# Four places for the bf16 parts in the projections, the first head's rows loaded inside them, and the second layer's weights loaded during the first MLP

### What does this kernel compute?

```python
# block 0
h = _ln(x) * (1 + sc_msa) + sh_msa
qkv = h @ w_qkv + b_qkv                        # windows of 128 tokens, shifted by 64
scores = jnp.einsum('bnqhd,bnkhd->bnhqk', q, k) / jnp.sqrt(D)
x = x + (softmax(scores) @ v @ w_so + b_so) * g_msa
...
top_s, top_i = jax.lax.top_k(scores, TOPK)     # cross-attention, 1601 keys
...
x = x + (silu(a) * b @ w_m2 + b_m2) * g_mlp    # a, b = halves of h @ w_m1 + b_m1
# block 1: softmax attention over 2048 keys, then over 1601 keys with a mask, then
h = gelu(xm3 @ fc1_w + fc1_b)
x = x + gate_ff * (h @ fc2_w + fc2_b)
```

### What does the change do?

The bf16 parts get four places, two in `work` and two in a part of `scratch`; each has a semaphore of its own, and job j waits for the puts of job j-4. After the puts of job 11 of 16 are issued, SyncE waits for the puts of jobs 0 to 7 and issues the loads of the first head's rows (of the first two heads for the window attention), on the same queue and ahead of the puts of jobs 12 to 15. The attentions leave these loads out. SyncE issues the five weights of the second layer at the start of the first MLP; the stage between the blocks issues only the two MLP weights and waits for the five.

```diff
-        part_b = work[:, 4 * QC:7 * QC].bitcast(BF16).rearrange("p (s t n) -> p s t n", s=2, t=3)
+        part_b01 = work[:, 4 * QC:7 * QC].bitcast(BF16).rearrange("p (s t n) -> p s t n", s=2, t=3)
+        part_b23 = scratch[:, 12 * QC:15 * QC].bitcast(BF16).rearrange("p (s t n) -> p s t n", s=2, t=3)
+        part_b = [part_b01[:, 0], part_b01[:, 1], part_b23[:, 0], part_b23[:, 1]]
...
-        project_sems = [sem(f"project_{n}") for n in ("psum", "f32", "p1", "step", "split", "put0", "put1", "v_ps", "v_ok")]
-
-        def project(r, v0, q_w, q_col, kv_src, kv_n, k_w, k_col, v_w, v_row):
+        project_sems = [sem(f"project_{n}") for n in ("psum", "f32", "p1", "step", "split", "put0", "put1", "put2", "put3", "v_ps", "v_ok")]
+
+        def project(r, v0, q_w, q_col, kv_src, kv_n, k_w, k_col, v_w, v_row, first_rows):
...
-                        wait(act, put[j % 2], 48 * ((j0 + j) // 2))
-                        act.activation(part_b[:, j % 2, 0, 0:n], ps[:, j % 4, 0:n], ACT.Identity, bias=bias, scale=scale
+                        wait(act, put[j % 4], 48 * ((j0 + j) // 4))
+                        act.activation(part_b[j % 4][:, 0, 0:n], ps[:, j % 4, 0:n], ACT.Identity, bias=bias, scale=scale
                                        ).then_inc(p1_ok, 1)
...
                         rows = dst[blk * P:(blk + 1) * P, :, c0:c0 + n]
-                        part = part_b[:, j % 2, :, 0:n]
+                        part = part_b[j % 4][:, :, 0:n]
                         if dst is q_dram:
-                            sp.dma_start(rows[:, 0:1, :], part[:, 2:3, :]).then_inc(put[j % 2], 16)
-                            sp.dma_start(rows[:, 1:6:4, :], part[:, 1:2, :].to_broadcast([P, 2, n])).then_inc(put[j % 2], 16)
-                            sp.dma_start(rows[:, 2:5, :], part[:, 0:1, :].to_broadcast([P, 3, n])).then_inc(put[j % 2], 16)
+                            sp.dma_start(rows[:, 0:1, :], part[:, 2:3, :]).then_inc(put[j % 4], 16)
+                            sp.dma_start(rows[:, 1:6:4, :], part[:, 1:2, :].to_broadcast([P, 2, n])).then_inc(put[j % 4], 16)
+                            sp.dma_start(rows[:, 2:5, :], part[:, 0:1, :].to_broadcast([P, 3, n])).then_inc(put[j % 4], 16)
                         else:
-                            sp.dma_start(rows[:, 0:3, :], part[:, 0:3, :]).then_inc(put[j % 2], 16)
-                            sp.dma_start(rows[:, 3:5, :], part[:, 0:2, :]).then_inc(put[j % 2], 16)
-                            sp.dma_start(rows[:, 5:6, :], part[:, 0:1, :]).then_inc(put[j % 2], 16)
-                    for s in range(2):
-                        sp.wait_ge(put[s], 48 * ((j0 + len(jobs)) // 2))
+                            sp.dma_start(rows[:, 0:3, :], part[:, 0:3, :]).then_inc(put[j % 4], 16)
+                            sp.dma_start(rows[:, 3:5, :], part[:, 0:2, :]).then_inc(put[j % 4], 16)
+                            sp.dma_start(rows[:, 5:6, :], part[:, 0:1, :]).then_inc(put[j % 4], 16)
+                        if j == len(jobs) - 5:
+                            for s in range(4):
+                                sp.wait_ge(put[s], 48 * ((j0 + len(jobs) // 2) // 4))
+                            first_rows(sp)
+                    for s in range(4):
+                        sp.wait_ge(put[s], 48 * ((j0 + len(jobs)) // 4))
...
-                    head_rows(sp, 0, 0)
-                    head_rows(sp, 1, 1)
                     head_rows(sp, 2, 2)
                     head_rows(sp, 3, 3)
...
-                    load_short(sp, 0, 0, nk, loaded)
-                    load_stack(sp, 0, 0, nk, loaded)
...
-                    load_stack(sp, 0, 0, nk, loaded)
...
+                if gated:
+                    @block.sync
+                    def _(sp):
+                        load_second(sp)
...
-            sp.dma_start(w_fc1, kpn("L1_xcond_fc1_w")).then_inc(up_loaded, 16)
-            sp.dma_start(w_down, kpn("L1_xcond_fc2_w")).then_inc(up_loaded, 16)
 
         def second_weights():
 
             with nc.Block() as block:
                 @block.sync
                 def _(sp):
-                    load_second(sp)
+                    sp.dma_start(w_fc1, kpn("L1_xcond_fc1_w")).then_inc(up_loaded, 16)
+                    sp.dma_start(w_down, kpn("L1_xcond_fc2_w")).then_inc(up_loaded, 16)
                     sp.wait_ge(w_loaded, 80)
 
+
+        def row_sems(pfx, n):
+            return [stage_sem(f"{pfx}_loaded{i}") for i in range(n)]
+
+        def rows_of(nk, loaded, short=False, heads=1):
+            def load(sp):
+                for h in range(heads):
+                    if short:
+                        load_short(sp, h, h, nk, loaded)
+                    load_stack(sp, h, h, nk, loaded)
+            return load
...
+        loaded = row_sems("win", 4)
         project(0, 0, block_of(w_qkv, 0), col("L0_xcond_b_qkv"), hT, TOK, block_of(w_qkv, C), col("L0_xcond_b_qkv") + 2,
-                all_of(w_qkv, 2 * C), "v0")
-        window_attention("win")
+                all_of(w_qkv, 2 * C), "v0", rows_of(TOK, loaded, heads=2))
+        window_attention("win", loaded)
...
```

More of the change, by code:

```diff
@@ L437, in project @@
             tiles = -(-kv_n // P)
-            psum_ok, f32_ok, p1_ok, step, split_ok, put0, put1, v_ps, v_ok = project_sems
-            put = [put0, put1]
+            psum_ok, f32_ok, p1_ok, step, split_ok, put0, put1, put2, put3, v_ps, v_ok = project_sems
+            put = [put0, put1, put2, put3]
             j0 = r * len(jobs)
@@ L485, in _ @@
                             s = j % 2
+                            part = part_b[j % 4]
                             dve.wait_ge(f32_ok, j0 + j + 1)
                             dve.wait_ge(p1_ok, j0 + j + 1)
-                            nc.vector.tensor_tensor(part_rest[:, s, 0:n], part_f32[:, s, 0:n], part_b[:, s, 0, 0:n],
+                            nc.vector.tensor_tensor(part_rest[:, s, 0:n], part_f32[:, s, 0:n], part[:, 0, 0:n],
                                                     ALU.subtract).then_inc(step, 1)
                             dve.wait_ge(step, 2 * (j0 + j) + 1)
-                            nc.vector.tensor_copy(part_b[:, s, 1, 0:n], part_rest[:, s, 0:n]).then_inc(step, 1)
+                            nc.vector.tensor_copy(part[:, 1, 0:n], part_rest[:, s, 0:n]).then_inc(step, 1)
                             dve.wait_ge(step, 2 * (j0 + j) + 2)
-                            nc.vector.tensor_tensor(part_b[:, s, 2, 0:n], part_rest[:, s, 0:n], part_b[:, s, 1, 0:n],
+                            nc.vector.tensor_tensor(part[:, 2, 0:n], part_rest[:, s, 0:n], part[:, 1, 0:n],
                                                     ALU.subtract).then_inc(split_ok, 1)
@@ L550, in split_max, with window_attention @@
                 split_step(dve, n, i, step, base, done)
-        def window_attention(pfx):
-            (loaded0, loaded1, loaded2, loaded3, rows_ok, v_ready, a_ready, step, parts_ok, mT_ok, mT_out, mrow_in, st_ok, p_ok, pv_ok, acc_out,
+        def window_attention(pfx, loaded):
+            (rows_ok, v_ready, a_ready, step, parts_ok, mT_ok, mT_out, mrow_in, st_ok, p_ok, pv_ok, acc_out,
              o_ps, o_read, o_step) = (stage_sem(f"{pfx}_{n}") for n in (
-                 "loaded0", "loaded1", "loaded2", "loaded3", "rows", "v_ready", "a_ready", "step", "parts", "mT", "mT_out", "mrow_in", "st", "p", "pv", "acc_out",
+                 "rows", "v_ready", "a_ready", "step", "parts", "mT", "mT_out", "mrow_in", "st", "p", "pv", "acc_out",
                   "o_ps", "o_read", "o_step"))
-            loaded = [loaded0, loaded1, loaded2, loaded3]
             q_at = [q_stack[:, 0, :], q_stack[:, 1, :], q_more[:, 0, :], q_more[:, 1, :]]
@@ L737, in _, with attention @@
                     finish(H - 1)
-        def attention(pfx, nk, mask=False):
+        def attention(pfx, nk, loaded, mask=False):
             KB = -(-nk // P)
@@ L752, in attention @@
             B_BANKS = (4, 5, 7)
-            (loaded0, loaded1, v_ready, a_ready, a_read, neg_ok, part_ok, parts_ok, mrow_in, st_ok, p_ok, pv_ok, acc_out,
+            (v_ready, a_ready, a_read, neg_ok, part_ok, parts_ok, mrow_in, st_ok, p_ok, pv_ok, acc_out,
              o_ps, o_read, inverse, o_step) = (stage_sem(f"{pfx}_{n}") for n in (
-                 "loaded0", "loaded1", "v_ready", "a_ready", "a_read", "neg", "part", "parts", "mrow_in", "st", "p", "pv",
+                 "v_ready", "a_ready", "a_read", "neg", "part", "parts", "mrow_in", "st", "p", "pv",
                  "acc_out", "o_ps", "o_read", "inverse", "o_step"))
-            loaded = [loaded0, loaded1]
             if mask:
@@ L1022, in _, with topk_attention @@
                     finish(H - 1, 1, NQC - 1)
-        def topk_attention(pfx):
+        def topk_attention(pfx, loaded):
             nk = CTX
@@ L1031, in topk_attention @@
             MC = 2 * QT
-            (loaded0, loaded1, v_ready, a_ready, scanned, copied, t_step, m_step, parts_ok, mT_ok, mT_out, mrow_in, thr_ok, marks_d,
```

(19 more changed lines are left out.)

### Where does the old version spend its time?

How to read it: one execution, slowest core, us unless ns; L and a number is a source line. 1 busy time by engine, 2 the same in 40 slices (tenths; PEclk the granted TensorE clock), 3 DMA queues, 4 the chain that set the end, 5 groups by cost and what they waited for, 6 DMA issues and landing times. The chain is left out here.

```text
span 3828.9 us, 68401 instructions
## 1 busy us (share of the span) xinstructions
PE 3220.9 (84%) x18645; PEld 1334.2 (35%) x18646; DVE 2769.0 (72%) x8967; ACT 2350.7 (61%) x3716; POOL 312.5 (8%) x1081
## 2 busy tenths in 40 slices
PE   5675788878888788837976999999986999999989
PEld 5453333333333333315541222222233222222246
DVE  3565999899989999834246888888865777777731
ACT  1343888787887788811124777777752677777731
POOL 1110000000000000001000000000010000000011
PEclk8887898898989999968987999999997999999989
DMA  3623000000000000000033111111104111111100
GB/s 132 194 64 125 16 9 9 9 10 16 10 9 9 17 9 9 2 5 33 1 114 91 30 30 29 29 29 29 30 1 131 35 32 26 26 26 28 25 1 22
DMA packets 128333, 139.13 MB, mean 36 GB/s; under 512 B 49988, under 2 KB 108208, under 8 KB 127509
## 3 DMA queue, kind: packets, MB, share of 16 engines
q1 hardware_dynamic: 122869, 129.87, 12.0%
q10 hardware_dynamic: 5152, 5.71, 0.5%
HBM read 85.30 MB, written 49.69 MB: 35 GB/s over the span
## 5 line engine op out<-in xcount | busy, mean ns | idle before, releaser
L975 DVE TENSOR_REDUCE part_max<-ps 128x1 f32<-128x1024 f32 (+1 forms) x1024 | 1103.0, 1104 | 313.5 <-PE ps L874 310.3
L949 ACT ACTIVATE work<-ps 128x512 f32<-128x512 f32 (+1 forms) x1856 | 1017.2, 597 | 347.9 <-PE ps L886 296.8
L886 PE MATMUL ps<-q_stack,k_stack 99*128 99x512 bf16 (+1 forms) x1856 | 659.2, 390 | 7.3 <-ACT work L949 5.6
L1293 ACT ACTIVATE work<-ps 128x512 f32<-128x512 f32 (+1 forms) x832 | 465.3, 600 | 196.6 <-PE ps L1191 195.8
L899 PE MATMUL ps<-work,v_head 128*32 128x512 f32 (+1 forms) x3712 | 534.6, 607 | 5.6 <-ACT work L949 3.7
L874 PE MATMUL ps<-k_short,q_short 49*128 49x512 bf16 (+1 forms) x2048 | 425.1, 388 | 64.7 <-DMA k_stack<-k_rows 51.7
L1188 PE MATMUL ps<-q_stack,k_stack 99*128 99x512 bf16 (+1 forms) x832 | 347.0, 417 | 128.7 <-ACT work L1293 119.5
L1353 DVE MAX8 w_cross<-scratch 128x8 f32<-128x80 f32 (+1 forms) x2560 | 413.4, 232 | 53.9 <-ACT scratch L1277 43.5
L1353 DVE MAX8 w_cross<-hT 128x8 f32<-128x80 f32 (+1 forms) x2560 | 421.9, 232 | 34.8 <-ACT hT L1277 33.8
L1167 PE MATMUL ps<-k_stack,q_stack 97*128 97x512 bf16 (+1 forms) x1024 | 235.1, 356 | 135.8 <-ACT scratch L1277 58.4
L1191 PE MATMUL ps<-neg_ident,scratch 128*128 128x128 bf16 (+1 forms) x3328 | 347.2, 230 | 0.0
(11 more groups left out here) (222 smaller groups left out, 3220.4 us busy)
## 6 DMA issues: line engine op xcount, KB each, us to landing
q_stack<-q_rows SPq DMA_DIRECT2D x56, 384.0 KB, 4.0
q_rows<-work SPq DMA_DIRECT2D x32, 384.0 KB, 2.9
q_short<-q_rows SPq DMA_DIRECT2D x64, 192.0 KB, 3.6
k_rows<-work SPq DMA_DIRECT2D x28, 384.0 KB, 2.6
k_stack<-k_rows SPq DMA_DIRECT2D x33, 300.2 KB, 4.1
k_stack<-k_rows SPq DMA_DIRECT2D x24, 384.0 KB, 4.9
q_rows<-work SPq DMA_DIRECT2D x32, 256.0 KB, 2.3
k_rows<-work SPq DMA_DIRECT2D x28, 256.0 KB, 2.9
```

The costliest lines, as they stand in the source:

```text
L886: nc.tensor.matmul(out, k_stack[0:B_ROWS, e, u * P:u * P + w], q_stack[0:B_ROWS, e, c * QC:(c + 1) * QC], start=True, stop=True).then_inc( ...
L949: act.activation(probs[0:w, slot_of(e, c, u), :], ps[0:w, bank_of(e, c, u), :], ACT.Exp).then_inc(p_ok, 1)
L975: nc.vector.reduce_max(part_max[:, c % 2, a:a + 1], s, axis=AX.X).then_inc(a_read, 1)
L1293: act.activation(probs[0:w, slot_of(at, u), :], ps[0:w, bank_of(at, u), :], ACT.Exp).then_inc(p_ok, 1)
```

### How long did it take before?

| what | us |
|---|---|
| kernel, median of 3 runs (lowest, highest) | 3838.01 (3833.56, 3846.68) |
| the profiled execution, its span | 3830.62, 3828.9 |
| TensorE busy | 3220.9 (84%) |
| VectorE, ScalarE busy | 2769.0 (72%), 2350.7 (61%) |

### Faster or slower?

The edit saved 1.6% of the run time.

The changed kernel takes 3776.18 us (median of 4 runs, 3772.88 to 3777.19) beside 3835.78 us for the kernel before (median of 4 runs), 59.6 us less; the ratio is 0.9838, 95% interval 0.9817 to 0.9858. The ratios in this text are estimated over all runs and differ a little from the quotients of the medians. The profiled execution took 3777.19 us, its span is 3775.5 us.

A forecast was written before the change was run, and what follows sets the result against it. The prediction took the projections to be bound by the loop from ScalarE over VectorE to the put and back. Stage gains 15 + 15 + 17 + 15 = 62 us plus 6 for weights gave 3838 - 68 = 3770 us, range 3757 to 3788.

The forecast's parts named there:

- TensorE's 2.58 us is the next limit: Four projections: with four places the put wait nearly goes; next limits TensorE 2.58 us a job, DMA 2.3, VectorE 2.25.
- The feared case: Projections and long attentions: DMA stuck at 246 GB/s, 3.2 us a job, lower clock costing 10 us; about 3845 us, slower 0.01.
- gains by stage: From the shorter loop and early loads: window 15 us, self 17, cross 15, top-k 15; 62 us in all.
- TensorE's own time: Window projection: TensorE's 16 jobs, one every 2.58 us, end near 125.8.
- that step: Window projection's end: last split, put, landing and the meeting of the engines take about 7 us after TensorE's jobs.
- 5.0 us between meeting and first matmul: Window stage: the load after the meeting (145.10 to 150.09) goes, 5.0 of the stage's 15 us.
- 1 to 4 us for the bytes pushed ahead of the last puts: Window stage: early loads push some 1.5 MB ahead of the last puts, costing 1 to 4 us.
- The weights' 6 us: Stage between the blocks: 8.2 us falls to about 2, gaining 6; the five loads cost nothing in the MLP.
- the sum: Whole kernel: 62 us from the four projection stages and 6 from the weights, 68 in all.
- The direction: Whole kernel: faster by over 0.3% given 0.96, within 0.3% 0.03, slower 0.01.

### Why was the prediction right, and what in it was mis-sized?

**The main cause.** The forecast was 3770 us, 68 less than before; measured were 3776.18 us, 59.6 less. Most of it is the four places for the bf16 parts. Before, ScalarE could write a job's first part only when the DMAs of the job two before had landed, and it waited 106.7 us for that in the four projections; a job took about 3.2 us though TensorE needs 2.58. With four places and the loads left after the meeting, those waits vanished, a job took 2.58 us, and the four projections up to the attention's first matmul were 42.2 us shorter; the kernel fell from 3829.19 to 3778.36 us with the early weights in it. With two places kept, and the early loads and early weights alone, ScalarE waited 119.1 us for puts and the kernel fell only to 3808.88 us.

**That TensorE's 2.58 us is the next limit, and the DMA engines can follow, held.** The forecast took from 0.70 busy at 237 GB/s that a job's 768 KB need some 2.3 us of the DMA engines. At the new pace they were 0.91 busy at 305 GB/s, so 2.58 x 0.91 = 2.35 us a job. The feared case, an end at 3845 with the DMA engines stuck at 246 GB/s, did not come.

**Two terms were mis-sized.** The forecast's gains by stage were 15 (window), 15, 17 and 15 us, 62 in all; measured are 10.6, 15.1, 15.1 and 11.4, 52.1 in all. These 9.9 us less are the miss; the weights gave 1.0 more than forecast. In the window stage it let the attention begin 50.5 us after the projection (135 less 84.47); it began after 55.1. Of these 4.6 us more, 2.9 are TensorE's time and 1.7 the early loads.

The first is TensorE's own time: 16 jobs at 2.58 us were to end 41.3 us after the first matmul. The first job takes 5.25 us (85.34 to 90.59), at a granted clock of 0.50, that is at 1.2 GHz, after TensorE had been busy for 10.4 of the 25.3 us before it, in the layer norm; then the clock is 0.99 and the pace 2.58. The last job so begins 41.5 us after the first, not 38.7, and the jobs end after 44.2. The profile before had this as well (84.47 to 89.72). From TensorE's end to the meeting the kernel with four places and late loads took 6.9 us, where the forecast had some 7, so that step held.

The second is the early loads. The forecast counted the 5.0 us between meeting and first matmul of the window stage as gained, against 1 to 4 us for the bytes pushed ahead of the last puts (its sum had 2.2), and gave the other stages no such term of their own. The kernel with four places and the loads after the meeting, against the changed kernel, in us:

| stage | early MB | meeting to first matmul, loads after it | same, loads early | meeting later, from the projection's first matmul | meeting later, from its last matmul | net gain by the last |
|---|---|---|---|---|---|---|
| window | 1.57 | 4.7 | 0.0 | 4.0 | 3.9 | 0.8 |
| top-k | 0.70 | 4.5 | 0.0 | 1.4 | 1.7 | 2.7 |
| self | 1.38 | 8.3 | 0.0 | 3.0 | 4.4 | 3.9 |
| cross | 1.25 | 9.7 | 3.0 | 5.8 | 4.9 | 1.8 |

The column from the last matmul is the fairer one, since it leaves out TensorE's first job, which is over long before the early loads are issued; over the executions with the same early loads the time from the last matmul to the meeting varies by some 0.6 us at most.

From 124 us on, behind the early loads, the DMA engines were 0.99 busy in the window stage, so 1.57 MB ahead of the last puts push the stage's end back. That it is the bytes, not their place, was shown twice. With twice the bytes loaded early in the window stage the attention began 6.1 us later still (61.2 us after the projection's first matmul). With the same bytes issued behind the last puts the window attention began after 54.98 us against 55.07, and the four stages together 1.5 us later. The pushed bytes cost 3.9, 1.7, 4.4 and 4.9 us, 14.9 in all, of the 24.1 us that the early loads saved behind the meeting. At the 317 GB/s of the window stage they would have cost 5.0, 2.2, 4.3 and 3.9 us. Cross, where six DMAs of the first head and the twelve puts behind them left SyncE issuing without a gap from 2876.52 to 2889.24, paid more than that; what the rest is made of stays open.

By the Trainium skill, "DMA: Bandwidth & Descriptors", section "Where 436 GB/s comes from", traffic between SBUF and HBM is bound at about 358 GB/s for one core; the estimate by it for 1.57 MB is 4.4 us. The measurements decide, and they differ from it both ways: the extra 1.57 MB took 6.1 us, the stretch in which loads and puts ran together had 287 GB/s, and the one from 131.0 to 138.6 had 382.

**The weights' 6 us held.** The stage between the blocks fell from 8.4 to 1.4 us, 7.0 less, and with the five weights loaded there again it took 8.8. In the first MLP the DMA engines had been idle but for 0.08 MB; the five loads landed within 10 us of its start, and it took 172.8 us, as before (172.7).

**What the sum left out.** In the two profiled executions the window attention was 3.3 us longer after and the self attention 3.7. Of the first, 1.4 us is VectorE's first cast of the maxima, 2.72 us instead of 1.31: it waits for the end of a memset on GpSimd that runs beside it, and without the load TensorE starts earlier within the same row of memsets, so that the cast meets an earlier part of one. With the second memset held back the cast took 0.17 us. The rest is not taken apart. TensorE's granted clock was 0.82 of full in the first 100 us of the window attention and 0.86 before; over the six profiled executions with four places or early loads and the memsets as they are it ranged from 0.77 to 0.84, and the stage from 151.5 to 155.7 us, but the lowest clock did not give the longest stage (0.77 with 154.6 us, 0.81 with 155.7).

The 3.7 us of the self attention belong to the execution and not to the change. TensorE was busy 805.59 us there for the 4480 matmuls that took 801.87 before. With the weights alone put back into their own stage, which leaves the self attention as it is in the changed kernel, the same matmuls took 801.67 us and the stage 836.8, and with the early loads behind the last puts 801.81 and 837.3 us; the kernel before had 837.0. Two further executions with the same self attention took 840.7 and 841.1.

**The direction was safe** because the stages follow one another with a meeting at each end, so that a projection's shorter time reaches the end whole: 52.1 + 7.0 = 59.1 us by the stages, 59.6 by the medians; the two profiled spans differ by 53.4, since in that pair of executions the two attentions were longer.

### What carries over to other kernels?

A loop that goes through a DMA and back to its own buffer takes, for each piece, the time of one round divided by the number of buffers, even when every engine and the DMA engines themselves look half idle: here two places and 3.2 us a job. Look for one engine's wait on landings in many equal pieces, and compare the pace with the engine that never waits.

Before moving a load ahead of a meeting, price its bytes as pushing back whatever the stage's end waits for. A DMA busy share below one in the stretch before does not make them free: at 0.91, with four places, 14.9 of 24.1 us saved were paid back, and at 0.76, with two places, the early loads brought no more (8.7 us against 9.9 on top of four places). The two gains came out nearly additive: 42.2 and 8.7 us alone, 52.1 together.

To compare one stage between two executions, leave out the part in which the clock is still low: the first job alone differed by up to 1.2 us.

### What did the runs show of the hardware that was not expected?

- VectorE's cast of 128x16 f32 values in SBUF to bf16 takes 0.17 us, but 1.31 to 3.50 us when a memset of GpSimd runs beside it. In each of the eight traces it ended some 0.03 us after a memset's end (155.65 and 155.62 before; 147.36 and 147.32 after), and with the memset held back the first cast was short and the second long. The reduction out of PSUM took 2.29 us with or without a memset beside it. By the Trainium skill, "SBUF — State Buffer", section "Who interferes with whom", a cast on VectorE can take a pair of ports that it shares with GpSimd, whichever comes second fully blocks, and a reduction never does; the trace agrees, with 2.72 us against 0.17.
- SyncE's issue of a DMA in the projections, 0.49 us in the median, took 3.33 and 2.71 us with twice the early bytes, while the DMA engines were full; up to 1.74 us showed in the changed kernel, and 0.72 at most before. It seems that DMA engines that are behind hold back the issuing engine too.
- In the window projection of the changed kernel TensorE's granted clock is 0.50 over the first job (5.25 us) and 0.99 from the next on (2.58 us a job). In its self projection the first job had a mean of 0.61 and took 4.33 us, and in the window projection of another execution 0.65 and 4.04 us.
- In the projections' steady part the DMA engines moved 305 GB/s with a busy share of 0.91. Full, they moved 287 GB/s while loads and puts ran together and 382 behind that; with twice the early bytes it was 290 GB/s from 124 to 137 and 376 from 137 to 145. So a busy share near one does not tell the rate.
